# LayerNorm's parts spread over the attentions' gaps, sums split between ScalarE and VectorE, signs regrouped, Pool's order changed

**Trace summary.** The page is one execution under the profiler, slowest core; times in us unless marked ns, Lnnn a source line. Parts: engine busy times, 40 slices in busy tenths (PEclk is TensorE's granted clock), DMA queues, the critical chain, the costliest instruction groups (busy, mean ns, idle before and its releaser), DMA issues.

```text
span 1008.5 us, 11472 instructions
## 1 busy us (share of the span) xinstructions
PE 908.8 (90%) x4260; PEld 445.8 (44%) x4260; DVE 554.6 (55%) x863; ACT 486.8 (48%) x634; POOL 376.0 (37%) x235
## 2 busy tenths in 40 slices
PE   8975586989789998999799879999999999999996
PEld 4543333444334443444355445455454444444442
DVE  1466864576866787677665657665651131131145
ACT  4524373776566865776675144547851023012210
POOL 0560503454755565566654801025541022012100
PEclk9996888999999998999999979999999999999999
DMA  9930052000000020110000000000000000100101
GB/s 354 417 132 0 0 201 107 1 30 29 32 30 30 1 86 26 33 58 29 2 29 29 1 1 1 1 1 1 1 1 1 1 1 0 42 1 1 42 13 72
DMA packets 9991, 46.23 MB, mean 46 GB/s; under 512 B 1488, under 2 KB 2256, under 8 KB 7120
## 3 DMA queue, kind: packets, MB, share of 16 engines
q1 hardware_dynamic: 9360, 44.46, 11.6%
q10 hardware_dynamic: 576, 1.05, 0.3%
HBM read 41.31 MB, written 4.19 MB: 45 GB/s over the span
## 4 chain that ended last, share of the span: by engine, by line
PE 53%; DVE 12%; POOL 11%; issue 11%; ACT 6%; DMA 2%; DVEq 2%; SPq 2%; ACTq 0%; POOLq 0%
PE bank L975 14%; PE bank L966 14%; PE bank L1093 11%; POOL attn L479 4%; PE bank L849 4%; PE bank L1040 3%; POOL attn L506 2%; DVE big L1296 2%; PE bank L861 2%; DMA sc_bc<-dsc_in 2%; POOL big L498 2%; DVE stats L1193 2%; ACT x_nat L604 2%; PE bank L931 1%; PE bank L901 1%
## 5 line engine op out<-in xcount | busy, mean ns | idle before, releaser
L966 PE MATMUL bank<-x_reg,big 128*128 128x512 f16 x1040 | 244.5, 382 | 6.7 <-ACT big L569 3.7
L975 PE MATMUL bank<-x_reg,big 128*128 128x512 f16 x1040 | 246.0, 383 | 0.5 <-ACT sring L662 0.5
L479 POOL TENSOR_TENSOR attn<-sring,attn 128x512 f16<-128x512 f32 x64 | 110.8, 1731 | 182.3 <-ACT attn L670 182.3
L1281 DVE SCALAR_TENSOR_TENSOR sring<-bank,u_sc,sring 128x512 f32<-128x512 f32 x108 | 80.3, 744 | 165.1 <-PE bank L975 149.4
L966 PEld LDWEIGHTS bank<-x_reg,big 128*128 128x128 fp8e4 (+1 forms) x1040 | 102.2, 98 | 132.3 <-issue 13.3
L975 PEld LDWEIGHTS bank<-x_reg,big 128*128 128x128 fp8e4 (+1 forms) x1040 | 102.8, 99 | 120.3 <-issue 5.1
L662 ACT ACTIVATE sring<-bank,g_sc 128x512 f32<-128x512 f32 x108 | 73.4, 680 | 132.0 <-PE bank L966 131.4
L1040 PE MATMUL bank<-big,attn 128*128 128x512 fp8e4 x512 | 126.1, 391 | 4.5 <-DVE attn L1373 2.7
L1296 DVE TENSOR_TENSOR big<-big 128x1408 f32<-128x1408 f32 x36 | 64.6, 1795 | 49.8 <-ACT big L649 49.7
L548 POOL TENSOR_TENSOR attn<-sring,attn 128x512 f16<-128x512 f32 x24 | 30.0, 1252 | 161.4 <-ACT attn L686 161.4
L604 ACT ACTIVATE x_nat<-x_nat,nv 128x512 f32<-128x512 f32 x60 | 44.2, 800 | 86.2 <-DVE nv L1189 86.2
(11 more groups left out here) (144 smaller groups left out, 1102.6 us busy)
## 6 DMA issues: line engine op xcount, KB each, us to landing
big<-w_in SPq DMA_DIRECT2D x24, 704.0 KB, 4.4
big<-gate_T_in SPq DMA_DIRECT2D x4, 1024.0 KB, 12.1
big<-up_T_in SPq DMA_DIRECT2D x4, 1024.0 KB, 21.8
x_nat<-x_nat_in SPq DMA_DIRECT2D x4, 1024.0 KB, 22.3
big<-down_T_in SPq DMA_DIRECT2D x4, 1024.0 KB, 19.7
x_reg<-x_T_in SPq DMA_DIRECT2D x3, 1024.0 KB, 19.7
out<-x_nat SPq DMA_DIRECT2D x3, 1024.0 KB, 5.0
x_reg<-x_T_in ACTq DMA_DIRECT2D x4, 256.0 KB, 5.9
```

The source lines that it names most:

```text
L479: pool.tensor_tensor(lring[:, n % 4, :], sring[:, n % 2, :], hring[:, n % 4, :], ALU.subtract).then_inc(ff[0].lo, 1)
L966: m = pe.matmul(gate_ps(n)[:, :], w, x, start=(i == 0), stop=(i == len(ops[0]) - 1))
L975: m = pe.matmul(up_ps(n)[:, :], w, x, start=(i == 0), stop=(i == len(ops[1]) - 1))
L1281: STT(out=sring[:, n % 2, :], in0=up_ps(n)[:, :], scalar=sc, in1=sring[:, n % 2, :], op0=ALU.mult, op1=ALU.mult).then_inc(f.h, 1)
```

**Starting point.**

| | before |
|---|---|
| time, median of 3 runs | 1008.84 us (1008.52 to 1010.35) |
| profiled execution: time, span | 1010.28 us, 1008.5 us |
| TensorE busy | 908.8 us (90%) |
| VectorE, ScalarE, Pool busy | 554.6, 486.8, 376.0 us |

**Reference program.**

```python
def _layernorm(x, axis=-1, eps=1e-05):
    m = jnp.mean(x, axis=axis, keepdims=True)
    v = jnp.var(x, axis=axis, keepdims=True)
    return (x - m) / jnp.sqrt(v + eps)

def _bitlinear(x, w, scale):                  # first FFN, factor 0.7
    w_abs = jnp.abs(w)
    thr = jnp.mean(w_abs) * THRESH_FACTOR
    wq = jnp.sign(w) * (w_abs > thr).astype(w.dtype)
    return jnp.einsum('bsd,od->bso', x, wq * scale)

def nf4_quant_dequant(w):                     # second FFN
    flat = w.reshape(-1, BLOCKSIZE)
    absmax = jnp.max(jnp.abs(flat), axis=1, keepdims=True)
    normalized = flat / jnp.where(absmax == 0, 1.0, absmax)
    idx = jnp.searchsorted(bounds, normalized)
    return (NF4_CODE[idx] * absmax).reshape(shape)
...
    x = L0_attn_x                             # (4, 512, 512), one head of 128
    x = _layernorm(x + _L0_attn_ref(...))
    x = _layernorm(x + _L0_ffn_ref(...))      # silu(gate) * up, hidden 2048
    x = _layernorm(x + _L1_attn_ref(...))
    x = _layernorm(x + _L1_ffn_ref(...))      # silu(gate) * up, hidden 1376
```

**Patch.** In both attentions the LayerNorm of the batch before is taken apart: statistics ahead of the evacuation of K, the root between the evacuations of K and V (or behind a multiplication by up), and its application on ScalarE at a new place. ScalarE takes the sums of chunks 8 and 9, VectorE keeps those of 10 and 11, one in each of two batches. ScalarE's signs are grouped otherwise. The output projection waits for the sums having been read (`v_sum`) and no longer for the threshold and the FFN's scales. In the quantizer Pool computes the whole numbers of the next tile ahead of the normalization and the scale product of stripes.

```diff
@@ -282,6 +282,7 @@
         v_bq = sem("v_bq")
         v_dsum = sem("v_dsum")
         v_thr = sem("v_thr")
+        v_sum = sem("v_sum")
         v_mdiag = sem("v_mdiag")
         v_sc0 = sem("v_sc0")
         v_end = sem("v_end")
@@ -507,16 +508,16 @@
 
             def quantizer(phase, n):
 
+                if n + 1 < len((CUM0, CUM1)[phase]):
+                    for m in steps_at(phase, n + 1):
+                        if m % NQ in (2, 4, 6):
+                            whole(m)
                 for s in range(NSTR + 4):
                     if FIRST_AT[s] == (phase, n + 2):
                         norm(s)
                 for s in range(NSTR + 4):
                     if DONE_AT[s] == (phase, n - 1):
                         dequant(s)
-                if n + 1 < len((CUM0, CUM1)[phase]):
-                    for m in steps_at(phase, n + 1):
-                        if m % NQ in (2, 4, 6):
-                            whole(m)
 
             def add_x(b, tiles):
                 pool.wait_ge(ff[0].y_rd, 4 * (b + 1))
@@ -701,35 +702,37 @@
             o_evac(0, 0)
             exps(0, 1)
             sum_abs(7)
+            q_evac(0, 2)
             ternary(0)
-            q_evac(0, 2)
             ternary(1)
+            sum_abs(8)
             pt_copy(0, 1)
+            normalize(0, 0, range(TT))
+            o_evac(0, 1)
+            exps(0, 2)
+            sum_abs(9)
+            q_evac(0, 3)
             ternary(2)
-            o_evac(0, 1)
-            normalize(0, 0, range(TT))
-            exps(0, 2)
             ternary(3)
             ternary(4)
-            q_evac(0, 3)
-            ternary(5)
             pt_copy(0, 2)
             x_hi(at[0], 0)
-            ternary(6)
             o_evac(0, 2)
             normalize(1, 1, range(TT))
             exps(0, 3)
+            ternary(5)
+            ternary(6)
             ternary(7)
+            pt_copy(0, 3)
             act.wait_ge(v_sc0, 1)
             silu(0, 0)
-            pt_copy(0, 3)
-            hi0(0)
             ternary(8)
             o_evac(0, 3)
+            hi0(0)
             silu(0, 1)
             normalize(2, 2, range(TT))
+            hi0(1)
             ternary(9)
-            hi0(1)
             ternary(10)
             ternary(11)
 
@@ -762,18 +765,12 @@
             act.wait_ge(v_bq, 2)
             act.wait_ge(nf.stt, NQ * STRIPES0)
             q_evac(1, 0)
-            exps(1, 0)
-            q_evac(1, 1)
-            pt_copy(1, 0)
-            normalize(7, B - 1, range(TT))
-            o_evac(1, 0)
-            for b in range(1, B):
+            for b in range(B):
                 exps(1, b)
                 if b + 1 < B:
                     q_evac(1, b + 1)
-                else:
-                    act.wait_ge(v_g1, 1)
-                    silu(1, 0)
+                if b in (1, 2):
+                    normalize(6 + b, (b + 2) % B, range(TT))
                 pt_copy(1, b)
                 if b == 1:
                     for kt in range(KT):
@@ -782,11 +779,14 @@
                 if b == 2:
                     x_hi(at[1], 0)
                 if b == 3:
-                    hi1(0)
+                    act.wait_ge(v_g1, 1)
+                    silu(1, 0)
                 o_evac(1, b)
-                normalize(7 + b, b - 1, range(TT))
+            hi1(0)
+            normalize(9, 1, range(TT))
             silu(1, 1)
             hi1(1)
+            normalize(10, 2, range(TT))
 
             def w_hi_group(c, g):
                 t, r = divmod(c, 2)
@@ -904,10 +904,9 @@
 
             def sums(b):
 
-                if b < 2:
-                    pe.wait_ge(a_sum, 4 * (b + 1))
-                else:
-                    pe.wait_ge(v_dsum, 4)
+                pe.wait_ge(a_sum, (4, 8, 10)[b])
+                if b == 2:
+                    pe.wait_ge(v_dsum, 2)
                 m = pe.matmul(Y[3][:, 0:4], ones[:, :], asum[:, 4 * b:4 * b + 4], start=True, stop=True)
                 if b == 2:
                     pe.wait_ge(v_mdiag, 1)
@@ -921,9 +920,7 @@
                 pe.wait_ge(a.o_sb, b + 1)
                 for t in range(TT):
                     if l == 0 and t == 3 and b < 3:
-                        pe.wait_ge(v_thr, b + 1)
-                    if l == 0 and t == 3 and b == 2:
-                        pe.wait_ge(v_sc0, 1)
+                        pe.wait_ge(v_sum, (1, 2, 4)[b])
                     pe.matmul(Y[t][:, :], oT[:, t * P:(t + 1) * P], wo, start=True, stop=True).then_inc(a.y_mm, 1)
 
             def transpose_x(b, kt, ps, done):
@@ -1132,7 +1129,9 @@
 
                 dve.wait_ge(t_sum, m + 1)
                 t = thr[:, m:m + 1]
-                dve.tensor_reduce(t, Y[3][:, 0:4], AX.X, ALU.add)
+                dve.tensor_reduce(t, Y[3][:, 0:4], AX.X, ALU.add).then_inc(v_sum, 1)
+                if m == 2:
+                    dve.tensor_reduce(fac[:, 1:2], Y[3][:, P:2 * P], AX.X, ALU.max).then_inc(v_sum, 1)
                 dve.drain()
                 TS(t, t, float(np.float32(0.7)) / (F0 * H), TINY, ALU.mult, ALU.max)
                 dve.drain()
@@ -1155,8 +1154,6 @@
                 TS(g_sc[:, :], g_sc[:, :], 1.0 / XSCALE, None, ALU.mult)
 
             def ffn0_scales_end():
-                dve.tensor_reduce(fac[:, 1:2], Y[3][:, P:2 * P], AX.X, ALU.max)
-                dve.drain()
                 pow2_of(fac[:, 2:3], fac[:, 1:2])
                 inverse_pow2(fac[:, 3:4], fac[:, 2:3], -4)
                 TS(u_sc[:, :], u_sc[:, :], 1.0 / XSCALE, fac[:, 3:4], ALU.mult, ALU.mult)
@@ -1382,23 +1379,25 @@
                 maxima(0, b)
                 if b:
                     y_evac(0, b - 1)
+                    layernorm_stats(b - 1, b - 1)
                 if b + 1 < B:
                     k_evac(0, b + 1)
+                    if b:
+                        rsqrt(b - 1, slice(0, TT)).then_inc(ln_st, 1)
                     v_evac(0, b + 1)
+                    pt_copy(0, b)
                 else:
+                    pt_copy(0, b)
                     silu_up(0, 0)
-                pt_copy(0, b)
+                    rsqrt(b - 1, slice(0, TT)).then_inc(ln_st, 1)
                 if b == 2:
                     x_lo(at[0], 0)
+                if b in (1, 2):
+                    down_sum(9 + b)
                 if b < 3:
                     threshold(b)
-                if b:
-                    layernorm(b - 1, b - 1)
                 if b == 0:
                     ffn0_scales()
-                if b == 1:
-                    for i in range(8, NCH):
-                        down_sum(i)
                 if b == 2:
                     ffn0_scales_end()
             silu_up(0, 1)
@@ -1457,15 +1456,19 @@
                 maxima(1, b)
                 if b:
                     y_evac(1, b - 1)
+                if b == 1:
+                    dve.wait_ge(ff[0].xb, B * TT)
+                    layernorm_stats(7, B - 1)
                 if b + 1 < B:
                     k_evac(1, b + 1)
+                    if b:
+                        rsqrt(6 + b, slice(0, TT)).then_inc(ln_st, 1)
                     v_evac(1, b + 1)
+                    pt_copy(1, b)
                 else:
+                    pt_copy(1, b)
                     silu_up(1, 0)
-                pt_copy(1, b)
-                if b == 0:
-                    dve.wait_ge(ff[0].xb, B * TT)
-                    layernorm(7, B - 1)
+                    rsqrt(6 + b, slice(0, TT)).then_inc(ln_st, 1)
                 if b == 1:
                     for kt in range(KT):
                         dve.wait_ge(fx_hi, kt + 1)
@@ -1474,8 +1477,9 @@
                 if b == 2:
                     x_lo(at[1], 0)
                 if b:
-                    layernorm(7 + b, b - 1)
+                    layernorm_stats(7 + b, b - 1)
             silu_up(1, 1)
+            rsqrt(10, slice(0, TT)).then_inc(ln_st, 1)
             y_evac(1, B - 1)
             layernorm(11, B - 1)
 
```

**Forecast.** TensorE, busy 90% of the span, was taken to set the end, so only its removed idle time counted: 1008.8 - 23 (first attention) - 6 (second) - 6 (first FFN) = 974 us, between 962 and 988; chance of faster 0.94.

**After the run.** Run time went down by 4.8%.

The changed kernel takes 959.54 us (median of 4 runs, 959.06 to 964.26) against 1009.19 us of the kernel before beside it: ratio 0.9517, 95% interval 0.9486 to 0.9549. That is 49.7 us less, and outside the predicted range of 962 to 988 us.

The account below looks back on a forecast made before the run.

Parts of the forecast that it names:

- -23 us in the first attention: First attention: idle waits of 17.8 and 10.1 us go, about 5 us is given back, net -23 us.
- -6 in the second: Second attention: the 9.8 us wait goes, later transposes of x cost about 2 us in each of two batches.
- -6 in the first FFN: First FFN: the 11.5 us that weight transposes wait for VectorE's subtraction shortens by about half, -6 us.
- the slow operations: First attention, VectorE: LayerNorm's tiny operations ahead of the maxima take 1.87 us each instead of 0.16 us.
- The 17.8 us wait: First attention: TensorE's longest idle stretch, for batch 2's exponentials, behind LayerNorm and four sums; all 17.8 us counted as gone.
- The 10.1 us wait of the output projection: First attention: its wait for the FFN scales goes, as only the reading of the sums is awaited now.
- Given back: First attention: two more signs before gate at about 1.9 us, plus some slow VectorE scale operations, cost about 5 us.
- Three signs: First attention: of the eight signs gate needs, three now stand behind batch 3's exponentials, where there was one.
- -9.8 us for the wait of the output projection: Second attention: the 9.8 us wait for the evacuation of O, which stood behind LayerNorm's application, goes.
- +4 us for transposes of x: Second attention: transposes of x wait for a later application, about 2 us in each of two batches.
- the 11.5 us of waits of the weight transposes: First FFN: their wait for VectorE's subtraction comes from quantizer steps waiting on Pool; shortens by about half, -6 us.
- The mechanism: First FFN: Pool's whole numbers ahead of products shorten the quantizer's waits on Pool; the products have tiles of slack.

**Why the prediction was wrong.**

The direction and the places were right and the size was not: 974 us was predicted, by -23 us in the first attention, -6 in the second and -6 in the first FFN. Measured were -29.9, -11.5 and -9.7 us, all three larger, and 959.54 us. Three steps failed. The sum counted TensorE's idle time alone and put the matmuls that run slowly behind a wait at nothing: TensorE's busy time fell by 4.8 us in the first attention and by 7.9 us over the kernel. In the second attention it left out 3.2 us of waits for exponentials. And in the first FFN it looked for the gain in a wait that stayed as it was, at 11.5 us.

**The main cause of the gain** is that LayerNorm no longer stands in the first attention between the threshold and the next batch's maxima, where Pool's rounding, which the threshold starts, slowed it. With the whole LayerNorm put back in that place and everything else changed, the kernel took 988.4 us, 28.8 of the 49.7 us (in its trace the first attention was 27.2 us longer); with the same LayerNorm put back ahead of the threshold, so that Pool started only after it, 967.1 us. So 21.3 us hang on where LayerNorm stands, and in the traces above all on the root running beside Pool: its ten operations took 10.3 us there and 2.7 us without Pool, which is 7.6 of the 9.6 us by which the maxima of batch 2 moved. The prediction named the slow operations, though it gave all of them the 1.87 us that two of the ten took; it did not say what slowed them.

That each tiny operation lasts about as long as one Pool operation (1.87 us beside roundings of 1.96 us, 1.15 us beside additions of 1.23 us, 0.16 us alone) reads as waiting for its neighbour to end, not as slower work. The ends say the same: with LayerNorm behind the threshold, each of the seven operations of batch 1 that lasted longer ended within 0.02 us of the end of a Pool operation. The Trainium skill, "SBUF — State Buffer", section "Who interferes with whom", states such a lock: VectorE and GpSimd share a pair of ports, and a VectorE operation that is in a two-port mode, or has two SBUF inputs while the GpSimd operation reads SBUF, and that GpSimd operation block each other for a whole instruction. The traces agree, also in that the statistics and the maxima, with one input each, kept their 0.6 us beside Pool.

**First attention, term by term.** The prediction counted 17.8 + 10.1 us of waits gone and 5 us given back.
- The 17.8 us wait went entirely: right. The sums that also stood there count for less: with all four put back the kernel took 964.6 us, 5.1 us more.
- The 10.1 us wait of the output projection went, but not for the reason given. It was put down to the projection waiting only for the sums having been read. With the longer wait put back the projection still did not wait; the time of that run, 963.9 us, does not decide by itself, but its trace has no such wait. The scales came early because LayerNorm had left the place in front of them.
- Given back were 2.2 us instead of 5: gate waited 5.9 us instead of 3.7 (`PE bank L966 <- ACT big L569: 3.7, 1, 3.7` before). Three signs stand in front of it now, as predicted, but of the operations on the scales only one was slowed noticeably.

The changed kernel's timeline shows that last point:

```profile
88.33 0.15 DVE L1121 TENSOR_SCALAR fac<-fac 128x1 int32<-128x1 int32 x1
88.56 1.50 DVE L1159 TENSOR_SCALAR u_sc<-u_sc,fac 128x16 f32<-128x16 f32 x1
...
93.95 5.51 ACT L570 ACTIVATE big<-big 128x2048 fp8e4<-128x2048 f32 x3
...
99.57 3.57 PE L963 MATMUL bank<-x_reg,big 128*128 128x512 f16 x8 [5.85 <-issue]
```

- The clock was left out. TensorE's waits up to gate fell by 37.9 - 12.8 = 25.1 us, the stage by 29.9 us; the other 4.8 us are matmuls that ran faster, 2.9 us of it in the sixteen shown here. Behind the idle stretch the kernel before had TensorE at a granted clock near the lower of its two levels (1.2 of 2.4 GHz), in the window 87 to 93 us; the same products of batch 3's Q and K in the changed kernel lie in 68 to 75 us. The two windows (start and end, length, busy us of each engine, granted clock, DMA share, GB/s):

```profile
87.00:93.00 6.00, 6.00 (x8) 2.46 (x9) 3.32 (x6) 5.31 (x8) 0.00 (x0) 0.56 0.00 0
```

```profile
68.00:75.00 7.00, 7.00 (x20) 3.17 (x19) 3.64 (x10) 3.53 (x4) 6.85 (x5) 1.00 0.00 0
```

Sixteen matmuls took 9.78 us before and 6.87 us after. Over the whole kernel this term is 7.9 of the 50.3 us between the two profiled executions.

**Second attention.** Predicted was -9.8 us for the wait of the output projection and +4 us for transposes of x that wait for a later application. Those waits came, at 3.4 us together. Missed were 3.2 us of waits for exponentials (3.8 us before, 0.6 us after) that had stood behind LayerNorm's application too, and again slowed matmuls: the eight of the output projection behind the long wait took 5.62 us before and 3.60 us after. The waits for exponentials before:

```profile
PE bank L849 <- ACT attn L581: 2.9, 2, 2.3
...
PE bank L966 <- ACT attn L581: 0.9, 1, 0.9
```

With the stage's old order put back the kernel took 971.0 us, 11.4 us more, so this order accounts for the stage's whole gain.

**First FFN.** Predicted was that the 11.5 us of waits of the weight transposes would be halved. That step failed: they stayed at 11.5 us. The mechanism was right in its first half: ScalarE's waits for Pool's whole numbers fell from 34.7 to 16.8 us. They had been paid for elsewhere, in ScalarE's and VectorE's other work behind those steps, above all LayerNorm's application and the splitting of x that the transposes of x wait for: in this stage those waits fell from 6.8 to 3.9 us and from 5.1 to 3.3 us. Before they were:

```profile
PE bank L931 <- ACT x_nat L604: 6.8, 2, 4.5
PE bank L931 <- DVE x_reg L1258: 5.1, 3, 2.0
```

With Pool's old order put back the kernel took 972.7 us, 13.2 us more. This stage took 404.9 to 408.9 us in the changed kernel and the runs that kept its Pool order, and 415.3 and 417.7 us with the old order, so the order is the cause, and its price is known to about 4 us.

The pieces put back one at a time (28.8, 13.2, 11.4, 5.1 us) sum to 58.5 us, more than 49.7: LayerNorm and the sums stood in front of the same maxima, so the two pieces may hold part of the same wait (no run put both back together), and the execution traced with LayerNorm back was also 3.3 us longer in the first FFN, whose length moves by that much with the same Pool order.

**What to carry to other kernels.**

When a wait before the bottleneck engine goes, count what the matmuls behind it gain from a higher granted clock too: here that was 7.9 us on top of 42.4 us of idle time. Where tiny VectorE operations last as long as Pool's, look at what starts Pool: putting them ahead of that start, without removing any, was worth 21.3 us. A wait that one engine's work causes need not show at the reader that the profile names first; follow the engine between them, which works through its program in order, to whatever stands next there.

**What was not expected of the hardware.**

Beside Pool's rounding, VectorE's operations on one number per partition kept 0.15 us (88.33 us of the changed kernel's timeline), while one on 16 numbers took 1.50 us (0.23 us without Pool, in the kernel before) and ones on 4 numbers took up to 1.87 us in the kernel before. The operation on one number and the one on 4 that took 1.87 us are of the same kind and type (TENSOR_SCALAR on int32). So in these rows the size of the operand decided which tiny operations were held up, and not all of them had to be counted as slow.

Pool is held up as well: the operation that multiplies 512 numbers per partition of the scales (L1160, 89.97 us of the changed kernel) began as one rounding ended and took 0.50 us (0.48 us without Pool, in the kernel before), and the rounding beside it took 2.21 instead of 1.98 us.
